# State mixer's gates: f32 transposes and rows from DRAM in place of three bf16 parts; turned states in halves

**Profiler page.** How to read it: one execution, slowest core, us unless ns; L and a number is a source line. 1 busy time by engine, 2 the same in 40 slices (tenths; PEclk the granted TensorE clock), 3 DMA queues, 4 the chain that set the end, 5 groups by cost and what they waited for, 6 DMA issues and landing times.

```text
span 2004.4 us, 29799 instructions
## 1 busy us (share of the span) xinstructions
PE 1677.5 (84%) x8672; PEld 1106.0 (55%) x8672; DVE 1536.5 (77%) x2139; ACT 1373.2 (69%) x3420; POOL 1203.9 (60%) x788
## 2 busy tenths in 40 slices
PE   5089886777777771898899997999998899988999
PEld 4067742444444560677433335999544333338999
DVE  6123379899999981233799997999888999988887
ACT  2322197788888724221899996888547899978885
POOL 4735503999999847354499992000598799980000
PEclk9599999899999985999999999999999999999999
DMA  9123392878777512333244543553662444544553
GB/s 297 52 76 107 135 123 80 272 252 260 251 255 262 190 51 71 86 101 129 95 173 168 213 168 138 181 187 127 159 173 57 158 168 171 209 154 166 181 184 102
DMA packets 148803, 319.77 MB, mean 160 GB/s; under 512 B 15104, under 2 KB 86563, under 8 KB 140369
## 3 DMA queue, kind: packets, MB, share of 16 engines
q1 hardware_dynamic: 140498, 302.05, 46.4%
q0 software_dynamic: 8192, 16.30, 2.4%
HBM read 213.35 MB, written 105.51 MB: 159 GB/s over the span
## 4 chain that ended last, share of the span: by engine, by line
PE 37%; DVE 24%; POOL 13%; issue 11%; ACT 8%; DMA 5%; DVEq 1%; SPq 0%; POOLq 0%; PEldq 0%; ACTq 0%; PEld 0%
PE ps L2279 11%; DVE arena L1652 6%; PE ps L1957 6%; PE ps L1970 6%; DVE arena L1658 5%; DVE arena L1650 5%; PE ps L2253 5%; POOL slot_inputs L618 4%; DMA arena<-state_gates 4%; POOL arena L697 2%; POOL arena L665 2%; ACT stage L966 2%; PE ps L2101 1%; PE ps L2419 1%; POOL c_phiT L665 1%
## 5 line engine op out<-in xcount | busy, mean ns | idle before, releaser
L2197 PE MATMUL ps<-arena 128*128 128x512 f32 x512 | 250.1, 611 | 13.7 <-POOL arena L697 13.5
L705 POOL TENSOR_TENSOR arena<-arena 128x864 f32<-128x864 f32 x128 | 210.1, 1642 | 73.1 <-DVE arena L1650 69.6
L2188 PE MATMUL ps<-c_phiT,arena 128*128 128x512 f32 x512 | 243.0, 598 | 5.6 <-DVE arena L1652 5.1
L697 POOL TENSOR_TENSOR arena<-arena 128x1024 f32<-128x1024 f32 x128 | 246.5, 1927 | 0.0
L2279 PE MATMUL ps<-arena 128*128 128x128 f32 x2048 | 238.8, 275 | 0.0
L2279 PEld LDWEIGHTS ps<-arena 128*128 128x128 f32 x2048 | 233.7, 192 | 1.0 <-issue 1.0
L630 POOL DMA_INDIRECT token_outputs<-arena x128 | 124.4, 971 | 140.9 <-DVE arena L1480 107.0
L1039 ACT ACTIVATE arena<-arena 128x32 f32<-128x32 f32 x640 | 195.7, 310 | 0.0
L1588 DVE TENSOR_TENSOR_SCAN arena<-ps,arena 128x1024 f32<-128x1024 f32 x84 | 189.3, 2274 | 4.3 <-POOL arena L665 2.0
L726 POOL COPY arena<-arena 128x512 f32<-128x512 f32 x16 | 22.2, 1389 | 275.4 <-PE ps L2241 275.4
L2197 PEld LDWEIGHTS ps<-arena 128*128 128x128 f32 x512 | 87.7, 189 | 163.8 <-issue 95.5
(11 more groups left out here) (248 smaller groups left out, 3838.2 us busy)
## 6 DMA issues: line engine op xcount, KB each, us to landing
arena<-state_gates SPq DMA_DIRECT2D x128, 512.0 KB, 4.9
logit_rows<-arena SPq DMA_DIRECT2D x128, 512.0 KB, 2.6
arena<-logit_rows SPq DMA_DIRECT2D x32, 1024.0 KB, 4.8
XN<-logit_rows SPq DMA_DIRECT2D x32, 1024.0 KB, 4.8
XT<-state_gates SPq DMA_DIRECT2D x40, 512.0 KB, 4.1
arena<-value_rows SPq DMA_DIRECT2D x32, 512.0 KB, 5.7
arena<-slot_inputs SPq DMA_DIRECT2D x32, 258.0 KB
arena<-in_L_ffn_w SPq DMA_DIRECT2D x32, 256.0 KB, 3.8
```

The source lines that it names most:

```text
L697: pool.tensor_tensor(Dd[:, r, :].rearrange("p (n q) -> p n q", q=PSLOT), Ed[:, r, :].rearrange("p (n q) -> p n q", q=PSLOT), over(rD[:, r, ...
L705: pool.tensor_tensor(Ed[:, r, PSLOT * NA:].rearrange("p (n q) -> p n q", q=PSLOT), Lc[:, r, PSLOT * NA:].rearrange("p (n q) -> p n q", q=P ...
L2188: ins = pe.matmul(pbank(2 * h + c), xts[:, r // 2, :], phiT[:, at:at + CHUNK], start=True, stop=True)
L2197: ins = pe.matmul(pbank(4 + 2 * h + c), xns[:, r // 2, :], Dd[:, r, CHUNK * c:CHUNK * (c + 1)], start=start, stop=stop, skip_group_check=True)
```

**Starting point.**

- time, median of 3 runs: 2007.7 us (2007.34 to 2012.68)
- the profiled execution: time, span: 2006.31 us, 2004.4 us
- busy of the whole span: TensorE, VectorE, ScalarE, GpSimd: 84%, 77%, 69%, 60%
- scans on VectorE (L1588), mean: 2274 ns
- input terms on GpSimd (L665), mean: 2002 ns
- granted TensorE clock, mean: 0.945 of full

**Computes.**

```python
def _mamba(x, W_in, conv_w, conv_b, W_xproj, W_dt, b_dt, A_log, D, W_out):
    xz = x @ W_in
    u, z = jnp.split(xz, 2, axis=-1)                     # 256 wide each
    up = jnp.pad(u, ((0, 0), (D_CONV - 1, 0), (0, 0)))
    uc = conv_b + sum((up[:, k:k + Tlen, :] * conv_w[:, k] for k in range(D_CONV)))
    uc = jax.nn.silu(uc)
    proj = uc @ W_xproj
    dt, Bm, Cm = jnp.split(proj, [DT_RANK, DT_RANK + D_STATE], axis=-1)   # 8, 16, 16
    delta = jax.nn.softplus(dt @ W_dt + b_dt)
    A = -jnp.exp(A_log)
    dA = jnp.exp(delta[..., None] * A)
    dBu = delta[..., None] * Bm[:, :, None, :] * uc[..., None]
    def step(h, inp):
        dA_t, dBu_t, C_t = inp
        h = dA_t * h + dBu_t
        y = jnp.einsum('bdn,bn->bd', h, C_t)
        return (h, y)
    ...
    y = ys.transpose(1, 0, 2) + uc * D
    y = y * jax.nn.silu(z)
    return y @ W_out
```

**Patch.** The low-rank product keeps one copy (32 rows of B and C, then the step's 9 rows) instead of three copies of B and C and the step's rows. The bf16 parts, ScalarE's copy for them and VectorE's four operations a chunk are gone. The columns of C come from 32 f32 transposes that now stand after the second of the eight step-size matmul pairs, and ScalarE copies them out after the second softplus. The rows of C for states 3, 9 and 13 come from DRAM into `C_rows`, two batches deep, and TensorE spreads them with an f32 matmul. Turning and weighing signal after each half of a state, and a spread's first half waits only for the first half of the weighing. ScalarE's weighing no longer waits for `scan_sum`.

```diff
-LOW = 96 + RANK + 1
+LOW = 2 * DS + RANK + 1
+WIDE = 104
...
             for v in range(CHUNKS):
-                sp_.wait_ge(sem("dts"), 2 * (v + 1))
+                sp_.wait_ge(sem("dts"), v + 1)
                 sp_.dma_start(bvals[:, CHUNK * v:CHUNK * (v + 1)], BCf[:, CHUNK * v:CHUNK * (v + 1)]).then_inc(sem("stored"), 16)
             sp_.wait_ge(sem("stored"), 16 * CHUNKS)
+            def gate_rows(b):
+                for i, n in enumerate(GATE_ROWS):
+                    sp_.dma_start(C_rows[i:i + 1, b % 2, :], bvals[DS + n:DS + n + 1, TIME * b:TIME * (b + 1)]).then_inc(sem("C_rows%d" % (b % 2)), 16)
+
             sp_.wait_ge(sem("x_ps"), CHUNKS)
+            sp_.wait_ge(sem("bc"), 1)
             for g in range(SCANS):
                 b, d, n = unit(g)
+                if g in (NB, 2 * NB):
+                    gate_rows(g // NB - 1)
+                if d == 0 and n == 8 and 1 <= b < BATCH - 1:
+                    sp_.wait_ge(sem("bc"), 1 + DVE_TERMS // BATCH * b)
+                    gate_rows(b + 1)
...
             def low_rank(v, b, h):
 
                 hold(act, sem("bc_ps"), v + 1)
-                act.activation(BCs[0:96, ds(b * TIME + CHUNK * h, CHUNK)], pbank(6 + h)[0:96, :], ACT.Copy).then_inc(sem("dts"), 1)
...
             def output_gates():
                 act.wait_ge(sem("bc"), 1)
-                act.activation(W_in[:, :], pbank(0), ACT.Copy).then_inc(sem("BCs"), 1)
+                for h in range(2):
+                    act.activation(W_in[:, 256 * h:256 * (h + 1)].rearrange("p (a n) -> p a n", n=DS),
+                                   pbank(4 + h).rearrange("p (a n) -> p a n", n=2 * DS)[:, :, DS:], ACT.Copy).then_inc(sem("C_cols"), 1)
...
             def weigh_turned(g):
                 b, d, n = unit(g)
-                if g:
-                    act.wait_ge(sem("scan_sum"), g - 1)
-                act.wait_ge(sem("turned"), g // 2 + 1)
-                if g == 0:
-                    act.wait_ge(sem("BCs"), CHUNKS + 1)
-                for j in range(PER_BATCH):
-                    ins = act.activation(turned[:, j, :], pbank(j // 4)[:, P * (j % 4):P * (j % 4 + 1)], ACT.Copy,
-                                         scale=CT[:, PER_BATCH * b + j, n:n + 1])
-                ins.then_inc(sem("weighed"), 1)
+                for h in range(HALVES):
+                    act.wait_ge(sem("turned"), HALVES * (g // 2) + h + 1)
+                    for j in range(4):
+                        ins = act.activation(turned[:, 4 * h + j, :], pbank(h)[:, P * j:P * (j + 1)], ACT.Copy,
+                                             scale=CT[:, PER_BATCH * b + 4 * h + j, n:n + 1])
+                    ins.then_inc(sem("weighed"), 1)
...
-            def split_bc(v, b, h):
-
-                S = BCs[:, ds(b * TIME + CHUNK * h, CHUNK)]
-                dve.wait_ge(sem("dts"), 2 * (v + 1))
-                if not below(v, 1):
-                    dve.wait_ge(sem("BCs"), v)
-                dve.tensor_tensor(bcf[0:96, :], pbank(6 + h)[0:96, :], S[0:96, :], ALU.subtract).then_inc(sem("bc_rest"), 1)
-                dve.wait_ge(sem("bc_rest"), v + 1)
-                dve.tensor_copy(bcm[64:96, :], bcf[64:96, :]).then_inc(sem("bc_mid"), 1)
-                dve.tensor_copy(S[32:64, :], bcf[32:64, :])
-                dve.wait_ge(sem("bc_mid"), v + 1)
-                dve.tensor_tensor(S[64:96, :], bcf[64:96, :], bcm[64:96, :], ALU.subtract).then_inc(sem("BCs"), 1)
...
             for v in range(1, CHUNKS):
                 steps(v)
+                if v == 1:
+                    pe.wait_ge(sem("dts"), CHUNKS)
+                    for j in range(TILES):
+                        at = 2 * DS * (j % 16)
+                        ins = pe.transpose(pbank(4 + j // 16)[:, at:at + 2 * DS], BCf[:, P * j:P * (j + 1)], ident[0:2 * DS, 0:2 * DS])
+                    ins.then_inc(sem("bc"), 1)
             pe.wait_ge(sem("sp1"), CHUNKS - 1)
-            pe.wait_ge(sem("BCs"), CHUNKS)
-
-            for j in range(TILES):
-                ins = pe.matmul(pbank(0)[:, DS * j:DS * (j + 1)], BCs[0:96, P * j:P * (j + 1)], row32[:, DS:2 * DS], start=True, stop=True)
-            ins.then_inc(sem("bc"), 1)
...
             def spread(g):
                 b, d, n = unit(g)
-                pe.wait_ge(sem("weighed"), g // 2 + 1)
-                for h in range(HALVES):
-                    ins = pe.matmul(pbank(h), row32[:, DS + n:DS + n + 1].to_broadcast([96, P]),
-                                    BCs[0:96, TIME * b + CHUNK * h:TIME * b + CHUNK * (h + 1)], start=True, stop=True)
+                pe.wait_ge(sem("C_rows%d" % (b % 2)), 16 * len(GATE_ROWS) * (b // 2 + 1))
+                i = GATE_ROWS.index(n)
+                for h in range(HALVES):
+                    pe.wait_ge(sem("weighed"), HALVES * (g // 2) + h + 1)
+                    ins = pe.matmul(pbank(h), ident[0:len(GATE_ROWS), i:i + 1].to_broadcast([len(GATE_ROWS), P]),
+                                    C_rows[:, b % 2, CHUNK * h:CHUNK * (h + 1)], start=True, stop=True)
                 ins.then_inc(sem("bc"), 1)
```

More of the change, by code:

```diff
@@ L55 @@
 POOL_STATES, DVE_STATES = (1, 5, 7, 11, 15), (3, 9, 13)
-TURNED_STATES, POOL_TERMS, DVE_TERMS = SCANS // 2, GROUPS * len(POOL_STATES), GROUPS * len(DVE_STATES)
+TURNED_STATES, POOL_TERMS, DVE_TERMS = HALVES * SCANS // 2, GROUPS * len(POOL_STATES), GROUPS * len(DVE_STATES)
+GATE_ROWS = sorted({n % DS for n in DVE_STATES})
 NW = 6
@@ L138, in build @@
         tri = sb("tri", [P, P], BF16)
-        row32 = sb("row32", [96, 32], BF16)
         onesb = sb("onesb", [P, P], BF16)
@@ L144, in build @@
         zero = sb("zero", [P, ROW])
-        W_bc3 = sb("W_bc3", [P, DT, LOW])
-        one_row = sb("one_row", [P, LOW], BF16)
+        W_low = sb("W_low", [P, DT, WIDE])
+        one_row = sb("one_row", [P, WIDE], BF16)
         A_neg = sb("A_neg", [P, DT, DS])
@@ L182, in build @@
         tri_f = cut([P])
-        row32_f = cut([32])[0:96, :]
         loads[0].append((tri_f, a["k_tri"]))
-        loads[1].append((row32_f, a["k_row32"]))
         cut = Cut()
@@ L218, in build @@
         delta2 = cut([BATCH * TIME])
-        BCs = cut([TOKENS], BF16)
+        C_rows = cut([2, TIME])[0:len(GATE_ROWS), :, :]
         sp_ln = XT[:, :, CONV_PAD:]
@@ L225, in build @@
         cacc = delta[:, 2560:2560 + DT * CHUNK].rearrange("p (d t) -> p d t", d=DT)
-        bcf = delta[:, 3584:3584 + CHUNK]
-        bcm = delta[:, 2304:2560].bitcast(BF16)
         cut.at = 0
@@ L663, in input_term @@
                     else:
-                        hold(pool, sem("turned"), (g - NW) // 2 + 1)
+                        hold(pool, sem("turned"), HALVES * ((g - NW) // 2 + 1))
                 pool.tensor_tensor(w[g % NW], dtu[:, g // DS % 2, :], Bs[:, g % NB, :], ALU.mult).then_inc(sem("scan_in"), 1)
@@ L954, in step_sizes @@
                 b, d = q // DT, q % DT
-                act.wait_ge(sem("weighed"), (DS * (q - 1) + 6) // 2)
+                act.wait_ge(sem("weighed"), HALVES * (DS * (q - 1) + 6) // 2)
                 act.activation(pbank(0, 2), dlt[d][:, TIME * b:TIME * (b + 1)], ACT.Copy).then_inc(sem("scan_fill"), 1)
@@ L959, in weigh_turned @@
                 b, d, n = unit(g)
-                if g:
-                    act.wait_ge(sem("scan_sum"), g - 1)
-                act.wait_ge(sem("turned"), g // 2 + 1)
-                if g == 0:
-                    act.wait_ge(sem("BCs"), CHUNKS + 1)
-                for j in range(PER_BATCH):
-                    ins = act.activation(turned[:, j, :], pbank(j // 4)[:, P * (j % 4):P * (j % 4 + 1)], ACT.Copy,
-                                         scale=CT[:, PER_BATCH * b + j, n:n + 1])
-                ins.then_inc(sem("weighed"), 1)
+                for h in range(HALVES):
[4 more added lines that the diff above has]
+                    ins.then_inc(sem("weighed"), 1)
             for v in range(CHUNKS - 1):
                 softplus(v)
+                if v == 1:
+                    output_gates()
+            act.wait_ge(sem("C_cols"), 2)
             decay(0)
@@ L974, in _ @@
             decay(1)
-            output_gates()
-            act.wait_ge(sem("BCs"), CHUNKS)
+            act.wait_ge(sem("dts"), CHUNKS)
             skip(0)
@@ L1431, in derive @@
                 dve.wait_ge(sem("consts1"), 16 * len(loads[1]))
-                dve.tensor_copy(W_bc3[:, :, 96:96 + RANK], W_x[:, :, 0:RANK])
-                dve.memset(W_bc3[:, :, 96 + RANK:97 + RANK], 0.0)
+                dve.tensor_copy(W_low[:, :, 0:2 * DS], W_x[:, :, RANK:RANK + 2 * DS])
+                dve.tensor_copy(W_low[:, :, 2 * DS:2 * DS + RANK], W_x[:, :, 0:RANK])
+                dve.memset(W_low[:, :, 2 * DS + RANK:WIDE], 0.0)
                 chain(dve.memset(one_row[:, :], 0.0))
[L1436 to L1439, removed]
+                chain(dve.memset(one_row[:, 2 * DS + RANK:LOW], 1.0 / P))
             dve.wait_ge(sem("ones"), 4)
@@ L1552, in project @@
```

(44 more changed lines are left out.)

**Estimate beforehand.** The prediction took VectorE and GpSimd, both nearly full, to bound the scan stage, so VectorE's delays are paid nearly in full. It summed 2007.7 + 7.5 - 1 + 1 = about 2015 us and took 2014.5, range 2003 to 2024.

**Effect.** Change in run time: +0.99%.

The changed kernel took 2028.18 us (median of 9 runs, 2025.79 to 2035.09) beside 2008.23 us before (10 runs): a ratio of 1.0099, 95% interval 1.0083 to 1.0115. It is slower by about 20 us. The profiled execution took 2025.39 us with a span of 2023.6 us, 19.2 us more than the span before.

The account below looks back on a forecast made before the run.

Parts of the forecast that it names:

- VectorE waits some 0.4 us at each of 24 spreads, 9.6 us: Scan stage, spread gate: the f32 spread ends near 610.7 instead of 609.79, so VectorE waits 24 x 0.4 = 9.6 us.
- About 2 us that GpSimd's balance and the halves give back: Scan stage: GpSimd's balance and earlier halves return about 2 us of VectorE's spread waits, leaving +7.5 us.
- Ahead of the scans the change comes out even: Before the scans: dropped splitting saves 1 us at most in the convolution loop; f32 transposes cost +1 us in softplus.

**Why the prediction was wrong.**

It said slower, at 2014.5 us with a range up to 2024; the time was 2028.18 us, 20 us over the kernel before instead of 6 or 7. The direction was right, and so was the place where the time goes; the price of the spread's wait was not.

**The main cause of the slowdown is the spread of C's row as an f32 matmul.** It takes TensorE 1.98 us where the bf16 one took 0.61, and VectorE, which has 0.5 us of slack there, waits for it. With this matmul alone put back to bf16 rate on a constant, and the rows from DRAM, the f32 transposes and the halves kept, the ratio to the kernel before went from 1.0099 to 0.9981, and first to last scan from 359.3 to 339.0 us: 20.3 us. VectorE's waits on it fell from 28.2 to 6.9 us. With the f32 spread alone put into the kernel before, that stretch rose from 342.6 to 381.7 us and the ratio was 1.0192. The Trainium skill, page FP8 and Floating Point Precision, section TensorE Precision Notes, says that a true f32 product takes four passes through the array. The traces agree in kind, not in the factor: a pair of 512-column spreads grew by 1.98 / 0.61 = 3.2.

**"VectorE waits some 0.4 us at each of 24 spreads, 9.6 us."** This is the step that failed: the term was too small. The spread was put behind the addition ahead of it on TensorE, and its end some 0.4 us behind VectorE's scans. That held for 13 of the 24, which waited 0.38 to 0.52 us, 6.4 us in all. The first, at the cold start of the stage, waited 7.1 us (3.9 before). Ten waited 1.2 to 1.8 us, 14.8 us together. The sum is 28.2 us, against 7.1 before: 21 us more instead of 9.6. The long ones fall in or shortly after stretches in which TensorE was granted half its clock: eight transposes took 1.70 to 1.97 us in one instead of 1.09, the spread started later, and VectorE waited 1.71 us. At the same place of the group before, at full clock, it waited 0.39 us. One full-clock timeline had been taken as the price of all 24. The kernel before had such stretches too, four in the same 310 us, and waits of 0.6 to 1.2 us behind each, beside 3.9 us at the first spread; at full clock its spread of 0.61 us ended in time.

**"About 2 us that GpSimd's balance and the halves give back."** The halves were worth more: in the kernel before, with nothing but ScalarE's wait for `scan_sum` taken out beside them, they took the stage from 342.6 to 338.6 us, ratio 0.9972 (0.9951 to 0.9994). They also soften the f32 spread, which then starts at the end of the addition and not at the end of the whole weighing: the spread in f32 costs 39 us of the stage without them and 20 us with them. GpSimd took up none of VectorE's waits; it waited for VectorE's scans, 22.4 us in the changed kernel and 5.7 before.

**"Ahead of the scans the change comes out even."** Dropping the bf16 splitting took next to nothing off the convolution loop's pace, 6.7 us a chunk with it and 6.6 without. From 280 to 320 us VectorE was busy 5.0 to 7.5 us of 10 in place of 9.1 to 9.6, and what it was spared it spent waiting for ScalarE's first tap, 23.3 us where it had been 10.2:

```profile
L1543 DVE SCALAR_TENSOR_TENSOR XN<-XN,c_conv_w 128x512 f32<-128x512 f32 x48 | 32.5, 744 | 23.3 <-ACT XN L839 23.3
```

The first scan started at 351.1 us instead of 352.8. With other edits to the spread and the halves it started at 352.6 to 354.3 us in the kernel before and at 351.4 to 354.1 us in the changed one, so 1.7 us is not clear of scatter.

**What the prediction did not have.** Behind the last scan the profiled execution was 4.2 us longer (1313.2 against 1309.0 us), where no instruction was changed. It does not come from the f32 spread: with the spread at bf16 rate it was 1313.9 us, with the halves alone in the kernel before 1310.1 us. The largest single difference, 3.3 us, is at one place in the second block's mixer, four scalings on VectorE beside GpSimd's products, before and after:

```profile
1433.73 1.63 DVE L1345 TENSOR_SCALAR stage<-X,ln_s 128x128 f32<-128x128 f32 x4
```

```profile
1446.97 4.92 DVE L1352 TENSOR_SCALAR stage<-X,ln_s 128x128 f32<-128x128 f32 x4
```

In the six edited kernels these four took 2.8 to 5.1 us, the kernel before with other spreads or with halves among them (2.8 to 3.6 us). So this is not tied to the change alone; what sets it, no run isolates.

**Is the low clock itself a result of the narrow spread?** That stays open. In the 62 stretches of 5 us from 380 to 690 us, the mean granted clock was below 0.95 in 4 before, in 11 after the change, and in 22 with the 3-partition f32 spread in the kernel before. The last fell to 9 with an f32 spread over 128 partitions, and first to last scan went from 381.7 to 371.9 us, but the ratios' intervals overlap (1.0162 to 1.0223 and 1.0128 to 1.0187). In the changed kernel 128 partitions brought 11 stretches to 9, the ratio from 1.0099 to 1.0050 (1.0025 to 1.0075) and first to last scan from 359.3 to 354.6 us: about 5 of the 20 us by the profile, about 10 by the ratio. The gate was a constant there and C's rows in the changed kernel, so partitions and data changed together. With a bf16 spread over 3 partitions the changed kernel had 7 such stretches, so 3 partitions alone do not bring the clock down as far as the f32 spreads did.

**What to carry to other kernels.**

Before a bf16 matmul between two full engines becomes an f32 one, count its new length in the slack of the one place where it is waited for, and count that slack at the lower clock as well: a place that is free at full clock may be on the path in every stretch that is granted half. Here the slack was 0.5 us at full clock and the matmul pair grew by 1.4 us; splitting its inputs into halves helped (20 us in place of 39), but the form of the matmul decided. Removing work from an engine (here VectorE's splitting) yielded nothing where it only waited longer for another engine.

**What was not expected of the hardware.**

- The granted clock of TensorE in the scan stage was no matter of its busy share alone: 0.98 before (237 of 310 us busy), 0.96 after (260), 0.81 with the spread put ahead of the addition (259), which took 2091.04 us. In that last kernel the engine waited for a weighing ahead of 21 spreads, 23.0 us in all, and in one such place the spread and the addition behind it took 3.75 and 3.76 us instead of 1.98 and 1.88. Why the clock was low there, no run shows. The Trainium skill, page TensorE: Matmul & The Clock Gate, section What's actually happening, says that the throttled state is the default and activity releases it. The traces agree where TensorE had been idle for 11.15 us before the first turned state: eight transposes took 1.94 us there instead of 1.04 to 1.09.
- An f32 matmul of 512 columns has the same length over 3 partitions as over 128, 587 and 592 ns a record, with two records to a matmul. Few partitions did not make it shorter.
- Moving one 2 us matmul pair ahead of another, on an engine that was busy 84% of the stage, took the ratio to the kernel before from 1.0099 to 1.0355, some 50 us more: GpSimd waited up to 5.9 us at a time for a buffer, and the granted clock fell to 0.81.
